# Seven output tiles resident while the matrix loads, one PSUM bank lent to parts of four more; gathers issued one at a time; a quantising step of two operations

### What does this kernel compute?

```python
x = _layernorm(x + _L0_gnn_ref(x, adj, adj))   # y = C @ (dinv * (A_sym + I) * dinv) ; y @ x
x = _layernorm(x + _L1_gnn_ref(x, adj, ...))   # attention over edges; zero features give adj-like sums
x = _layernorm(x + _L2_gnn_ref(x, adj, ...))   # quantise: round(min(x/alpha, 1) * 15), times quantised weight, then adj @ support
x = _layernorm(x + _L3_gnn_ref(x, adj, ...))   # masked attention of every row over all rows
# x is 2048 x 512, adj is 2048 x 2048 and sparse
```

### What was edited?

While loading, tiles 0 to 6 stay in seven banks. The eighth bank takes partial sums: strips 0 to 3 of tile 7, 0 to 7 of tile 8, 0 to 9 of tile 9, 0 to 5 of tile 10, one tile after the other; ScalarE copies each partial sum to SBUF, and VectorE adds it to the rest of that tile later, with one more operation ahead of `first_out`. Tiles 7 to 10 then need 12, 8, 6 and 10 strips after loading, and the first product's tiles from 8 on go round seven banks and no longer three. The feature gathers are issued one per layer-norm step instead of all six ahead of the first. `quantised` has one operation less.

```diff
+RESIDENT = 7
+FILLERS = (((7, 0, 1, 0), (7, 1, 2, 1), (7, 2, 3, 2), (7, 3, 4, 3)),
+           ((8, 0, 2, 4), (8, 2, 4, 5), (8, 4, 6, 6), (8, 6, 8, 7)),
+           ((9, 0, 2, 8), (9, 2, 4, 9), (9, 4, 6, 10), (9, 6, 8, 11), (9, 8, 10, 12)),
+           ((10, 0, 2, 13), (10, 2, 6, 14)))
...
+    FIRST_BANKS = (0, 1, 2, 4, 5, 6, 7, 0)
     def bank(s):
+        if s < 0:
+            return RESIDENT
+        if s < SECOND:
+            return FIRST_BANKS[s]
         return s % 3 if s < THIRD else (s - THIRD) % 2
...
# GpSimd
             gather(OWN + 1)
...
-            for t in range(OWN, CT):
-                pool.indirect_dma_start(x[:, t, :], None, x2_dram, ...).then_inc(S(f"x2_in{t}"), 16)
+            x2_again(OWN)
             for m in range(CT + OWN):
                 pool.wait_ge(S("aggr"), T + m + 1)
...
                 gather(m + OWN + 2)
+                x2_again(m + OWN + 1)
...
# ScalarE
+            def part_out(n):
+                act.wait_ge(S("part_psum"), n + 1)
+                act.activation(part_sum[n], psum[:, RESIDENT, :], ACT.Copy).then_inc(S("part_sum"), 1)
             for k in range(T):
                 summed(k)
                 v1_high(k)
+                for n, job in enumerate(FILLERS):
+                    if job[-1][3] == k - 1:
+                        part_out(n)
...
# VectorE, first_out(i)
-                dve.scalar_tensor_tensor(w, x[:, i, :], beta[:, i:i + 1], psum[:, b, :], ALU.mult, ALU.add)\
-                    .then_inc(S("w_made"), 1)
+                if i in fillers:
+                    n, end = fillers[i]
+                    dve.wait_ge(S("part_sum"), n + 1)
+                    dve.tensor_tensor(part_sum[n], part_sum[n], psum[:, b, :], ALU.add).then_inc(S("part_all"), 1)
+                    dve.wait_ge(S("part_all"), n + 1)
+                dve.scalar_tensor_tensor(w, x[:, i, :], beta[:, i:i + 1], part_sum[n] if i in fillers else psum[:, b, :],
+                                         ALU.mult, ALU.add).then_inc(S("w_made"), 1)
...
# VectorE, quantised(m)
-                chained(dve.tensor_scalar(qbuf, x2, r_act, 1.0, ALU.mult, ALU.min))
-                chained(dve.tensor_scalar(qbuf, qbuf, ACT_STEPS, MAGIC, ALU.mult, ALU.add))
+                chained(dve.tensor_scalar(qbuf, x2, r_steps, ACT_STEPS, ALU.mult, ALU.min))
...
-                dve.tensor_scalar(q16[m % 2], qbuf, MAGIC, None, ALU.subtract).then_inc(S("q16"), 1)
+                dve.tensor_scalar(q16[m % 2], qbuf, MAGIC, MAGIC, ALU.add, ALU.subtract).then_inc(S("q16"), 1)
...
# TensorE, while loading
             for k in range(T):
                 pe.wait_ge(S("v1_low"), k + 1)
-                for j in range(HT):
+                for j in range(RESIDENT):
...
+                for n, job in enumerate(FILLERS):
+                    for i, first, end, at in job:
+                        if at == k:
+                            filler(n, i, first, end, job[-1][2])
...
-            for i in range(HT, T):
-                product(i - HT, i, v1, None, ALL, "p1_done")
+            for i in range(RESIDENT, T):
+                first = fillers[i][1] if i in fillers else 0
+                product(i - HT, i, v1, None, range(first, T), "p1_done", first)
```

More of the change, by code:

```diff
@@ L189, in structured @@
     unread = [pair_b[:, 4 * b:4 * b + 4].rearrange("p k h d -> p (k h d)").bitcast(FP32) for b in range(2)]
+    part_sum = [pair_b[:, 8 + n].rearrange("p h d -> p (h d)").bitcast(FP32) for n in range(len(FILLERS))]
+    fillers = {job[0][0]: (n, job[-1][2]) for n, job in enumerate(FILLERS)}
     qT = [pair_a[:, T - 2 + b, 0, :].rearrange("p (k c) -> p k c", c=P) for b in range(2)]
@@ L257, in structured @@
     wstats, wmv, wmean, wvar, wscale, wtmp = col(24), col(2), col(), col(), col(), [col() for _ in range(4)]
-    r_act, c_sup = col(), col()
+    r_act, r_steps, c_sup = col(), col(), col()
     rho_sum = col(T)
@@ L302, in bank_free @@
             return ("h_made", T - 1 + m) if m < 2 else ("h3_made", m - 1)
-        s -= 3
         if s < 0:
-            return "w_made", s + 4
-        return ("w_made", HT + s + 1) if s < SECOND else ("h_made", s - SECOND + 1)
+            return "part_sum", len(FILLERS)
+        if s < SECOND + 3:
+            users = [b for b in range(HT)] + [bank(n) for n in range(SECOND)]
+            until = HT + s if s < SECOND else T
+            return "w_made", max(n + 1 for n in range(until) if users[n] == bank(s))
+        return "h_made", s - 3 - SECOND + 1
     def b_turned(t, k):
@@ L445, in gather, with x2_again @@
                     .then_inc(S("gathered"), 16)
+            def x2_again(t):
+                if t >= CT:
+                    return
+                pool.indirect_dma_start(x[:, t, :], None, x2_dram,
+                                        bass.IndirectOffsetOnAxis(ap=node_of[:, t - OWN:t - OWN + 1], axis=0))\
+                    .then_inc(S(f"x2_in{t}"), 16)
             pool.wait_ge(S("node_of"), 1)
@@ L453, in _ @@
                 pool.wait_ge(S(f"x2_stored{b}"), 16 * (T // 2))
-            for t in range(OWN, CT):
-                pool.indirect_dma_start(x[:, t, :], None, x2_dram,
-                                        bass.IndirectOffsetOnAxis(ap=node_of[:, t - OWN:t - OWN + 1], axis=0))\
-                    .then_inc(S(f"x2_in{t}"), 16)
+            x2_again(OWN)
             for m in range(CT + OWN):
@@ L721, in constants @@
                 chained(dve.reciprocal(r_act, act_alpha))
+                chained(dve.tensor_scalar(r_steps, r_act, ACT_STEPS, None, ALU.mult))
                 chained(dve.reciprocal(wtmp[1], act_alpha2))
@@ L1177, in _, with filler @@
                 pe.matmul(psum[:, 0, 0:2 * P], ident[:], mem.mean_matrix[:].bitcast(FP16), start=True, stop=True)
+            def filler(n, i, first, end, till):
+                if first == 0:
+                    pe.wait_ge(*((S("part_sum"), n) if n else (S("r_turned"), 1)))
+                for k in range(first, end):
+                    for h in range(2):
+                        last = pe.matmul(psum[:, RESIDENT, :], B[:, k, i * P:(i + 1) * P], v1[:, k, h, :],
+                                         start=(k == 0 and h == 0), stop=(k == till - 1 and h == 1),
+                                         skip_group_check=True)
+                if end == till:
+                    last.then_inc(S("part_psum"), 1)
             for k in range(T):
                 pe.wait_ge(S("v1_low"), k + 1)
-                for j in range(HT):
-                    if (k, j) == (0, HT - 1):
-                        pe.wait_ge(S("r_turned"), 1)
+                for j in range(RESIDENT):
                     for h in range(2):
@@ L1190, in _, with product @@
                         last.then_inc(S("p1_done"), 1)
-            def product(s, i, v, ready, tiles, done):
-                if tiles[0] == 0:
+                for n, job in enumerate(FILLERS):
+                    for i, first, end, at in job:
+                        if at == k:
+                            filler(n, i, first, end, job[-1][2])
+            def product(s, i, v, ready, tiles, done, first=0):
+                if tiles[0] == first:
                     name, value = bank_free(s)
@@ L1201, in product @@
                         last = pe.matmul(psum[:, bank(s), :], B[:, k, i * P:(i + 1) * P], v[:, k, h, :],
-                                         start=(k == 0 and h == 0), stop=(k == T - 1 and h == 1),
+                                         start=(k == first and h == 0), stop=(k == T - 1 and h == 1),
                                          skip_group_check=True)
```

### What does the profiler show before the change?

The page is one execution under the profiler, slowest core; times in us unless marked ns, Lnnn a source line. Parts: engine busy times, 40 slices in busy tenths (PEclk is TensorE's granted clock), DMA queues, the critical chain, the costliest instruction groups (busy, mean ns, idle before and its releaser), DMA issues.

```text
span 398.3 us, 5367 instructions; the slowest of 8 cores (389.8 to 398.3 us)
## 1 busy us (share of the span) xinstructions
PE 360.3 (90%) x2022; PEld 175.0 (44%) x2022; DVE 274.5 (69%) x547; ACT 169.7 (43%) x226; POOL 65.5 (16%) x139
## 2 busy tenths in 40 slices
PE   2798889899997979999999999999988899999890
PEld 1333333344442434444444445554437475556440
DVE  0775564599739267899888768897566573767962
ACT  1655666441533540555454333424235244264440
POOL 5221122300000002221021121101272110000000
PEclk9999899999998999999999999999999999999997
DMA  6999999961380733445422204022776332000001
GB/s 173 330 310 287 310 328 326 315 254 14 109 294 40 195 116 142 154 132 154 164 81 79 80 29 132 28 96 78 196 240 223 116 107 84 2 1 2 0 2 58
DMA packets 16209, 57.58 MB, mean 145 GB/s; under 512 B 2201, under 2 KB 2993, under 8 KB 12978
## 3 DMA queue, kind: packets, MB, share of 16 engines
q1 hardware_dynamic: 12530, 45.12, 36.3%
q0 software_dynamic: 1344, 7.87, 6.0%
q10 hardware_dynamic: 2304, 4.20, 2.8%
HBM read 52.45 MB, written 4.73 MB: 144 GB/s over the span
## 4 chain that ended last, share of the span: by engine, by line
PE 43%; DVE 17%; DMA 17%; ACT 8%; issue 7%; POOL 5%; SPq 2%; DVEq 0%; POOLq 0%; ACTq 0%
PE psum L1201 26%; DMA arena<-in_x 10%; PE psum L1300 5%; DMA arena<-in_adj 4%; ACT big L471 3%; PE psum L1233 3%; DMA arena<-in_adjT,arena 2%; DVE arena L683 2%; DVE big L688 2%; POOL arena L455 2%; DVE arena L747 2%; PE psum L1360 1%; PE psum L1485 1%; PE psum L1413 1%; PE psum L1384 1%
## 5 line engine op out<-in xcount | busy, mean ns | idle before, releaser
L1201 PE MATMUL psum<-big 128*128 128x512 f16 x768 | 172.8, 382 | 5.5 <-DVE arena L683 2.6
L1201 PEld LDWEIGHTS psum<-big 128*128 128x128 f16 x768 | 74.4, 99 | 93.4 <-issue 4.9
L1186 PE MATMUL psum<-big 128*128 128x512 f16 x256 | 60.7, 394 | 9.2 <-DVE big L673 9.1
L1300 PE MATMUL psum<-big 128*128 128x512 f16 x256 | 58.7, 379 | 0.4 <-issue 0.4
L1186 PEld LDWEIGHTS psum<-big 128*128 128x128 f16 x256 | 24.7, 101 | 45.2 <-DVE big L673 16.1
L1300 PEld LDWEIGHTS psum<-big 128*128 128x128 f16 x256 | 24.2, 98 | 26.7 <-issue 0.9
L471 ACT ACTIVATE big<-arena 128x2048 f32<-128x2048 f32 x16 | 30.5, 1904 | 10.8 <-DMA arena<-in_x 10.6
L518 ACT ACTIVATE arena<-psum,small 128x512 f32<-128x512 f32 x16 | 11.0, 687 | 51.5 <-PE psum L1233 51.5
L740 DVE SCALAR_TENSOR_TENSOR arena<-arena 128x2048 f32<-128x2048 f32 (+15 forms) x16 | 20.6, 1284 | 17.0 <-DMA arena<-in_adj 17.0
L482 ACT ACTIVATE big<-arena,small 128x512 f16<-128x512 f32 x16 | 11.4, 720 | 43.8 <-DVE arena L683 43.8
L673 DVE SCALAR_TENSOR_TENSOR big<-arena,small,big 128x512 f16<-128x512 f32 x16 | 12.0, 750 | 25.6 <-ACT big L476 25.6
(11 more groups left out here) (225 smaller groups left out, 431.7 us busy)
## 6 DMA issues: line engine op xcount, KB each, us to landing
arena<-in_adj SPq DMA_DIRECT2D x17, 1024.0 KB, 8.0
arena<-in_x SPq DMA_DIRECT2D x16, 256.0 KB, 9.3
x_scratch<-arena ACTq DMA_DIRECT2D x16, 256.0 KB, 3.8
arena<-row_scratch SPq DMA_DIRECT2D x1, 1024.0 KB, 11.4
arena<-in_adjT SPq DMA_DIRECT2D x1, 1024.0 KB, 12.4
big<-in_L_w SPq DMA_DIRECT2D x1, 1024.0 KB, 13.6
arena<-in_W_k SPq DMA_DIRECT2D x1, 1024.0 KB, 5.7
arena<-in_W_qT SPq DMA_DIRECT2D x1, 1024.0 KB, 5.4
```

What stands on the lines that cost most here:

```text
L1186: last = pe.matmul(psum[:, j, :], B[:, k, j * P:(j + 1) * P], v1[:, k, h, :], start=(k == 0 and h == 0), stop=(k == T - 1 and h == 1), ski ...
L1201: last = pe.matmul(psum[:, bank(s), :], B[:, k, i * P:(i + 1) * P], v[:, k, h, :], start=(k == 0 and h == 0), stop=(k == T - 1 and h == 1) ...
L1300: last = pe.matmul(psum[:, bank(THIRD + t), :], b_turned(t, k), v3[:, k, h, :], start=(k == 0 and h == 0), stop=(k == T - 1 and h == 1), s ...
```

### How long did it take before?

| what | value |
|---|---|
| time, median of 3 runs | 403.63 us (401.24 to 403.67) |
| profiled execution | 400.19 us, span 398.3 us (slowest core, core 2) |
| PE busy | 360.3 us, 90% |
| DVE busy | 274.5 us, 69% |
| ACT busy | 169.7 us, 43% |
| L1186, matmuls while loading | 256 of 128x512, 60.7 us busy; idle before them 9.2 us, of which 9.1 after DVE L673 |
| L1201, first product from tile 8 on, and second product | 768 of 128x512, 172.8 us busy; 5.5 us idle before them |
| DMA rate from 10 to 80 us | 290 to 331 GB/s |
| L455, the six feature gathers | in the chain that ended last with 1.6% |

### What happened to the run time?

Change in run time: +1.0%.

The changed kernel takes 407.91 us (median of 18 runs, 406.55 to 413.17) where the kernel before takes 404.01 us (18 runs, 401.24 to 407.09): a ratio of 1.0105, 95% interval 1.0085 to 1.0125. It is about 4 us slower. On another chip the same pair came to 1.0175 (1.0122 to 1.0228).

A forecast was written before the change was run, and what follows sets the result against it. It took DMA to bound loading, then a chain through VectorE, ScalarE's squares and two reloads. Terms +2.2 (sums), +0.8 (last strips), +0.5 (clock), -3 (gathers), -0.2 (quantising) gave +0.3 us: 403.9 us, range 399.5 to 408.5.

The forecast's parts named there:

- a way to the fast end of its range: Added sums fall into VectorE's idle time and the gathers give back all 3.9 us: 399.5 us; faster by over 1%: 0.2.
- earlier tiles gain nothing after loading: First product after loading: 24 fewer matmuls, about 5.7 us, shorten nothing, since TensorE doesn't end that stretch.
- loading is bound by DMA: Loading stage: DMA at 290 to 331 GB/s sets the pace, leaving TensorE some 9 us idle for fillers.
- TensorE's fuller last strips: End of loading: strip 14 carries 22 matmuls, not 16, so the last strip's first tile starts later, about +0.8 us.
- The added sums: VectorE after loading: three of four sums precede the squares releasing the first reload, about 0.75 us each, +2.2 us.
- The clock: TensorE, done earlier, waits longer for the last halves and its clock may sag: +0.5 us.
- The gathers: Around the first layer norm: spreading GpSimd's six gathers shortens TensorE's waits, which sum to 3.9 us: -3 us.

### Why the prediction's range held and its sum fell short

The main cause of the slowdown: the change takes TensorE's work out of a stretch that TensorE doesn't end, and pays for it with copies in ScalarE's loading loop, with additions on VectorE ahead of the reloads that the chain waits for, and with a slow clock when TensorE starts the second product. With the three costs taken off (copies moved from ScalarE's loading loop to VectorE; the additions left out, so that the strips worked out early are missing from four tiles; useless matmuls in TensorE's waits) the kernel took 398.93 us where the changed kernel took 408.22 and the kernel before 401.12 on the same chip.

The prediction was 403.9 us, +0.3 us, in a range of 399.5 to 408.5. The measured time was 407.91 us, +3.9, near the upper end, and 1.05% slower: the outcome "slower by over 1%", to which it gave 0.23. It named a way to the fast end of its range and none to the slow end, so it is in part luck that the range reached far enough. What it had right is that the earlier matmuls gain nothing and that the additions cost 2 us. Its account of loading was wrong, and its prices for the clock and the gathers were off; all three made the forecast too fast.

- **That earlier tiles gain nothing after loading was right.** The prediction read from the rows that VectorE never waited for the first product's later matmuls, and that the chain runs through VectorE, ScalarE's squares and reloads into three buffers. After the change TensorE's waits ahead of the first and second product's matmuls grew from 5.5 to 11.3 us: its lead became idle time.

- **The step that failed most: "loading is bound by DMA".** The high DMA rate was taken for the limit, so that ScalarE's copies were given no price. In the trace ScalarE's turn per strip (row sum, wait for GpSimd's power, split) is 3.95 us, and from the eleventh strip on at most one turn on any core, before or after the change, begins with a wait put down to DMA: there ScalarE's program order sets the pace, though it is idle for a third of each turn. Each of the three copies inside the loop adds 0.79 to 1.32 us of waiting for TensorE's fillers and 0.60 us for the copy itself, and makes the turn 5.33 to 5.87 us; together that is some 4.8 us. In the first ten strips ScalarE did wait for loads, and these waits shrank by some 2 us (2.9 to 0.8 in the median core), which hid that much of the 4.8. VectorE's first split of a tile after loading (`v2_low`) came 3.1 us later in the median core; 0.8 us was forecast, and that only for TensorE's fuller last strips (this part was there: VectorE waited 1.6 us for its first eviction and no longer 0.8). With the three copies on VectorE that split came back to 79.7 us (79.8 before), and the kernel took 403.62 us, 1.0065 of the kernel before.

- **The added sums were sized right.** The forecast was +2.2 us ahead of the reload. Leaving them out shortened the stretch from that first split to the check of the third block of the matrix, which waits for this reload, by 2.1 us (35.7 to 33.6). That run's whole time, 1.0096 of the kernel before, doesn't show it clearly, so in whole time their share stays uncertain.

- **The clock was sized too low.** The forecast was +0.5 us, for which the prediction gave no row. TensorE, done early, ran two matmuls at a time between waits of 4.45, 2.90 and 2.74 us; the granted clock fell from 1.00 to 0.50, and the 50 matmuls after the last wait took 12.72 us where they had taken 10.96. With useless matmuls in the waits the clock stayed at 1.00 and they took 10.96 us; the stage to the third product became 2.6 us shorter than the changed kernel's, and the kernel took 1.0073 of the time before. 0.50 and 1.00 are the levels of 1.2 and 2.4 GHz. The Trainium skill, "TensorE: Matmul & The Clock Gate", section "What's actually happening", says that the slow clock is the default and that activity releases it; this trace agrees, with 0.50 from 151 to 159 us, among the waits, and 1.00 where the useless matmuls filled them.

- **The gathers were sized too high.** The forecast was -3 us. The prediction put TensorE's 3.9 us of waits in that stage down to GpSimd's six gathers ahead of the first layer norm, and counted on most of it. But the norm's own input was there only at 293.06 us (VectorE in the kernel before: start, length, what):

```profile
292.88 0.18 DVE L784 BATCH_NORM_AGGREGATE small<-small 128x2 f32<-128x6 f32 x1
```

GpSimd finished the gathers at 295.02: at most 2 us were theirs. And a gather that stood ahead of the first norm now stands between the first and the second (0.96 us). TensorE's waits there fell from 3.9 to 3.2 us only. With the new gathers and quantising on the old loading the kernel took 399.12 us, 0.9978 of the kernel before, an interval that includes 1.

Together: +3.1, +2.8 and +2.1 us in the medians of the stages, less about 0.5 us at the end, against a forecast of +0.3 us for all. These add up to more than the 3.9 us between the timed medians, in part because the profiled execution of the kernel before, 400.19 us, was quicker than each of its timed runs; on the other chip the medians lay 7.1 us apart.

### What carries over to other kernels?

Before work is moved out of a stretch, ask which engine's instruction ends it; if the consumers never waited for the producer, an earlier producer only waits itself, and here TensorE came back from its waits at half clock. A stage with a high DMA rate may be paced by an engine that is a third idle: look for turns of constant length without DMA waits, because what is put into that engine's program order is paid for, and more where it first has to wait for another engine. Here three turns grew by some 4.8 us in sum, and loading by 3.1. Put such side work on the engine that has slack inside the turn; the same copies cost some 3 us on ScalarE and nothing that could be seen on VectorE.

### What did the runs show of the hardware?

- How far a wait reaches past its end: while TensorE ran two matmuls between waits of 2.74 to 4.45 us, the clock was granted at 0.50, and of the 12.72 us of matmuls that followed, 1.76 us were lost to it. With 40 useless matmuls in the waits it was 1.00 from 149 to 161 us, where the waits and these matmuls lie.

- Two cores of a pair (0 and 1, 2 and 3, and so on) can fare unevenly with their reloads. From the start of the fourth check to that of the fifth, with the last large reload between, cores 0 to 7 took 12.3, 10.9, 13.0, 10.8, 13.0, 10.8, 13.4, 10.9 us before the change and 11.0, 12.8, 10.9, 13.6, 10.9, 13.8, 11.2, 12.7 us after it. In every pair of these two traces the core that comes to it later in its own span takes 1.5 to 2.8 us more, and the slowest core of all is one of these. It isn't always so: with all three costs off, cores 0 and 1 took 10.8 us each. That the shared memory does it was not tried. The Trainium skill, "HBM Reference", section "Specifications (TRN2)", says that the two cores of a pair share the bandwidth of their memory; the numbers agree with it, and no run here separates it from other causes.
